# Mixture-of-experts kernel: the shared expert placed between the routed experts, and result rows fetched by the number of experts that have landed

## The chip, the cores and the metric

The kernel runs on one core of one Trainium2 chip. The metric is the device time of one execution in microseconds (us). Engines are named as the profile names them: PE is TensorE's matmul side, PEld its weight loads, DVE is VectorE, ACT is ScalarE, POOL is GpSimd, SP is SyncE, which here only issues transfers.

## The reference

Inputs are x and a context, both (8, 128, 256): B = 8 batches of T = 128 tokens with C = 256 channels. All is float32. Two layers are computed.

```python
# layer 1: a decaying scan over the tokens of each batch, on k = layernorm(x), v = context
x = x + wkv(time_decay, time_first, layernorm(x), ctx)
# layer 2: 32 routed experts, 4 per token, and one shared expert
h = rmsnorm(layernorm(x)) * norm_w                      # (1024, 256)
scores = softmax(h @ gate_w.T); topk_w, topk_ids = top_k(scores, 4); topk_w /= sum(topk_w)
for each expert e:                                       # at most 256 rows each
    g, u = split(rows_of(e) @ w13[e]); rows_out = (silu(g) * u) @ w2[e]
routed[token] += rows_out * topk_w
shared = silu(h @ shared_gate_w) * (h @ shared_up_w) @ shared_down_w
x = x + layernorm(x) + routed + shared
```

The inputs are fixed. Worked out from them with the reference: no expert gets more than 212 rows, 14 of the 32 get more than 128 and one of these more than 192. If each token's four experts are ordered from the highest number to the lowest, the lowest expert that occurs at the first place is 6, at the second 2, at the third 1, at the fourth 0.

## The kernel before, in words

**Attention stage.** A software pipeline over the 8 batches (`run` with lags per stage, L201). DVE does the scan, the quotient and the selection of the four experts per token; PE transposes and computes the gate's logits (L819) and the running row numbers (`positions`, L827 and L829); ACT and POOL do the normalisations. Each batch also has `shared_up` (L839): the gate and up products of the shared expert for this batch, eight recorded matmuls of 128 columns, which ACT copies from PSUM into `gu_all` (`shared_to_sbuf`, L459). POOL then scatters the batch's normalised rows into `rows_in` in DRAM with four indirect transfers (`scatter`, L343), one for each place k in the token's order of experts; experts are ordered from high to low. All four count on the semaphore of the batch, `scattered[b]`.

**Between the stages.** DVE and ACT finish gate times up of the shared expert for all batches at once (L468, L671); PE waits for this, then multiplies by the shared down matrix in four pieces of two batches (L859), which DVE adds to `base_all` (L685). Eight further recorded matmuls (L864) write nothing that is used. SP waits for all eight `scattered[b]` (L255) before it loads the first expert's rows (`load_rows`, L246).

**Expert loop.** Experts run from 31 down to 0; step e of the loop handles expert 31 - e. For each, SP has loaded up to 256 rows six steps ahead (`XB = 6`), PE transposes them (L870), ACT copies them to SBUF with the norm weight (L473), PE does gate and up (L883), ACT silu (L478), DVE the product (L742), PE the down product (L900), DVE the copy to SBUF (L746, semaphore `f_yo`), and POOL scatters the two halves of 128 rows to `rows_out` in DRAM (`scatter_out`, L356). PE's order in step e is: transposes of e+1, gate and up of e, down of e-1. Matmuls for rows above 128 and above 192 stand in branches. POOL waits for nothing in this loop but `f_yo`. `rows_out` has four quarters, one for each place in the token's order.

**Tail.** SP fetches the four quarters of `rows_out` back, 1 MB each (L285 for the first three, L288 for the last one in four pieces). The first is fetched when 29 experts have landed in DRAM, but SP also waits for `f_yo` of all 32 experts and issues `store_last(1)` ahead of it; the second, third and fourth need 30, 31 and 32 experts landed. For half of the batches DVE adds the weighted rows (L769), for the other half PE sums them with diagonal weights (L939) on top of `base_all` (L932); ACT copies (L499) and the output is stored (L292, L501).

```python
for r in range(K):
    sp.wait_ge(row_out[r], 32 * SETTLED if r == 0 else 32)
    if r == 0:
        sp.wait_ge(s["f_yo"], E)
        store_last(1)
```

## Time and profile before

| | |
|---|---|
| three runs | 217.66, 218.33 and 224.99 us; median 218.33 |
| the profiled execution | 218.26 us, of which the span of the program's instructions is 216.5 us |
| granted TensorE clock over the span | 0.827 |
| busy | PE 139.0 us (64%), DVE 116.7, POOL 107.1, ACT 83.1 |
| chain that ended last | PE 45%, issue 21%, DVE 17%, DMA 6% |
| attention stage | 0 to about 80 us |
| between the stages | about 80 to 92 us |
| expert loop | 92 to about 196 us |
| tail | 196 to 216.5 us |

The sum of PE's busy time says little here, since each stage has its own limit. What decides is what each stage's first and last piece of work waits for: so the chain of waits and the timeline at the seams of the stages are read beside the busy times.

### The profile page before, as it was taken

What the parts mean: (1) busy time and instruction counts of PE and PEld (TensorE: products, weight loads), DVE (VectorE), ACT (ScalarE), POOL (GpSimd) and SP (SyncE); (2) the same over time, 40 slices, a digit from 0 to 9 for tenths busy, and PEclk for the clock granted to TensorE, in tenths of its full rate; (3) what the DMA queues carried; (4) which work ended last, traced back from release to release, by engine and by line L of the source; (5) the groups of instructions that cost most, each with busy time, mean ns of one, the idle gap of its engine ahead of it and who ended that gap; (6) DMA issues with size and microseconds to landing.
All of it is one profiled execution on the core that took longest, in us unless ns stands there. A gap on an engine that the chain in (4) does not pass through costs nothing.

```text
span 216.5 us, 2803 instructions
## 1 busy us (share of the span) xinstructions
PE 139.0 (64%) x711; PEld 118.4 (55%) x711; DVE 116.7 (54%) x397; ACT 83.1 (38%) x231; POOL 107.1 (49%) x133
## 2 busy tenths in 40 slices
PE   0012347788767715879849946959598859693583
PEld 0001226577646604568639836848496848582462
DVE  1019689999996413638453823546354545241362
ACT  2020667765663332056243715545344234200002
POOL 2052011587877776004746773756375747377000
PEclk9999999656785555999976996987889976969599
DMA  5999999999993232799996533635254411015995
GB/s 150 316 350 340 340 340 348 348 366 375 372 353 126 83 118 91 208 302 317 372 355 181 167 95 84 184 102 155 75 145 116 129 55 42 16 50 156 349 328 196
DMA packets 42802, 46.50 MB, mean 215 GB/s; under 512 B 4170, under 2 KB 40726, under 8 KB 42781
## 3 DMA queue, kind: packets, MB, share of 16 engines
q1 hardware_dynamic: 37584, 37.17, 55.3%
q0 software_dynamic: 4608, 8.54, 11.3%
q10 hardware_dynamic: 588, 0.53, 0.7%
q8 instruction: 11, 0.18, 0.3%
q14 instruction: 11, 0.08, 0.1%
HBM read 27.95 MB, written 22.45 MB: 233 GB/s over the span
## 4 chain that ended last, share of the span: by engine, by line
PE 45%; issue 21%; DVE 17%; DMA 6%; ACT 4%; POOL 4%; another core or an unknown queue 1%; ACTq 0%; POOLq 0%; DVEq 0%
PE bank L883 19%; PE bank L900 9%; PE bank L870 6%; DVE S L555 4%; DMA w_all<-rows_out 3%; DMA rows_out<-w_all,pick_idx 3%; PE bank L859 3%; ACT xT L473 2%; PE bank L839 2%; DVE ND L568 2%; PE bank L939 2%; POOL rows_out L356 2%; DVE x L598 1%; PE bank L802 1%
## 5 line engine op out<-in xcount | busy, mean ns | idle before, releaser
L356 POOL DMA_INDIRECT rows_out<-w_all,pick_idx x64 | 62.6, 978 | 45.0 <-DVE w_all L746 27.3
L883 PE MATMUL bank<-xT,w_all 128*128 128x128 f32 (+2 forms) x256 | 49.3, 344 | 11.9 <-ACT xT L473 11.7
L883 PEld LDWEIGHTS bank<-xT,w_all 128*128 128x128 f32 x256 | 43.3, 224 | 14.5 <-issue 14.0
L473 ACT ACTIVATE xT<-bank,cols 128x256 f32<-128x256 f32 x64 | 26.8, 473 | 33.0 <-PE bank L870 28.0
L343 POOL DMA_INDIRECT rows_in<-n_row,slot_all x32 | 32.3, 1010 | 9.2 <-issue 9.2
L742 DVE TENSOR_TENSOR act_t<-sg,bank 128x256 f32<-128x256 f32 x32 | 13.4, 420 | 42.6 <-ACT sg L478 25.2
L900 PE MATMUL bank<-w_all,act_t 128*128 128x256 f32 x92 | 29.0, 424 | 9.1 <-issue 6.5
L746 DVE COPY w_all<-bank 128x512 f32<-128x512 f32 x32 | 22.0, 688 | 7.1 <-PE bank L900 3.8
L478 ACT ACTIVATE sg<-bank 128x256 f32<-128x256 f32 x32 | 12.3, 384 | 35.1 <-PE bank L883 30.4
L900 PEld LDWEIGHTS bank<-w_all,act_t 128*128 128x128 f32 x92 | 17.4, 212 | 12.1 <-issue 11.3
L870 PE MATMUL bank<-ident,xg 128*128 128x128 f32 x92 | 16.6, 292 | 0.1
L839 PE MATMUL bank<-hT,sgu 128*128 128x128 f32 x64 | 15.8, 426 | 0.0
L870 PEld LDWEIGHTS bank<-ident,xg 128*128 128x128 f32 x92 | 13.1, 153 | 4.5 <-issue 1.6
L334 POOL TENSOR_TENSOR rs<-ve,neg_half 128x2 f32<-128x2 f32 x8 | 5.7, 716 | 17.5 <-DVE ve L617 17.4
L839 PEld LDWEIGHTS bank<-hT,sgu 128*128 128x128 f32 x64 | 14.0, 321 | 0.0
L939 PE MATMUL bank<-w_all,v_all 128*128 128x256 f32 x32 | 9.4, 457 | 6.8 <-DMA w_all<-rows_out 6.8
L769 DVE SCALAR_TENSOR_TENSOR base_all<-w_all,base_all 128x256 f32<-128x256 f32 x16 | 6.7, 479 | 10.2 <-DMA w_all<-rows_out 10.1
L939 PEld LDWEIGHTS bank<-w_all,v_all 128*128 128x128 f32 x32 | 7.2, 232 | 9.1 <-DMA w_all<-rows_out 8.0
L802 PE MATMUL bank<-ident,Y 128*128 128x128 f32 x16 | 4.7, 390 | 10.7 <-DVE Y L592 8.3
L555 DVE TENSOR_TENSOR_SCAN S<-decay,bank 128x512 f32<-128x512 f32 x8 | 9.7, 1210 | 1.1 <-PE bank L794 1.1
L794 PE MATMUL bank<-ident,ek 128*128 128x128 f32 x16 | 4.9, 407 | 7.4 <-DVE ekv L549 7.2
L802 PEld LDWEIGHTS bank<-ident,Y 128*128 128x128 f32 x16 | 2.2, 183 | 13.0 <-DVE Y L592 10.0
(116 smaller groups left out, 193.4 us busy)
## 6 DMA issues: line engine op xcount, KB each, us to landing
w_all<-in_L_ffn_w_dram SPq DMA_DIRECT2D x12, 1024.0 KB, 9.8
rows_in<-xT SPq DMA_DIRECT2D x32, 264.0 KB, 6.4
xg<-rows_in SPq DMA_DIRECT2D x32, 264.0 KB
w_all<-rows_out SPq DMA_DIRECT2D x3, 1024.0 KB, 6.3
rows_out<-w_all,pick_idx POOLq DMA_INDIRECT x64, 6.3
w_all<-rows_out SPq DMA_DIRECT2D x4, 256.0 KB, 5.1
x_all<-in_x_dram SPq DMA_DIRECT2D x1, 768.0 KB, 5.9
v_all<-in_ctx_dram SPq DMA_DIRECT2D x1, 768.0 KB, 8.2
```

The source lines that it names most:

```text
L343: pool.indirect_dma_start(rows_in, bass.IndirectOffsetOnAxis(ap=slot_all[:, b, k:k + 1], axis=0), n_row[:, b, :], None)\
L356: pool.indirect_dma_start(rows_out, bass.IndirectOffsetOnAxis(ap=pick_idx[:, e, a:a + 1], axis=0), yo[e][:, a, :], None, bounds_check=PICK ...
L473: last = act.activation(xT[:, j, h, :], FX[j][:, h, :], ACT.Copy, scale=nw[:, h:h + 1])
L478: act.activation(sg[:, j, :], FG[j][:, 0, :], ACT.Silu).then_inc(s["f_s"], 1)
L555: dve.tensor_tensor_scan(S[:, j].rearrange("p a h t -> p (a h t)"), decay[:, :, :, :].rearrange("p a h t -> p (a h t)"), XT[j].rearrange(" ...
L742: dve.tensor_tensor(act_t[:, j, :], sg[:, j, :], FG[j][:, 1, :], ALU.mult).then_inc(s["f_a"], 1)
L746: dve.tensor_copy(yo[expert(e)], FY[e % 2]).then_inc(s["f_yo"], 1)
L839: last = nc.tensor.matmul(SGU[:, a, :], sgu[:, h, a, :], hT[:, j, h, :], start=(h == 0), stop=(h == HC - 1))
L870: last = nc.tensor.transpose(FX[j][:, h, a * P:(a + 1) * P], xg[e % XB][:, a, h * P:(h + 1) * P], ident[:, :])
L883: last = nc.tensor.matmul(FG[j][:, a, 0:slots], w13_all[:, expert(e), h, a, :], xT[:, j, h, 0:slots], start=(h == 0), stop=(h == HC - 1))
L900: return nc.tensor.matmul(FY[j][:, a, :], act_t[:, j, a * P:(a + 1) * P], w2_all[:, expert(e), :], start=True, stop=True)
L939: last = nc.tensor.matmul(FT[q], diag[:, q, r, :], G[r][:, SUMS_DVE + q, :], start=False, stop=(r == K - 1))
```

## The change: what it does

- `shared_up`, its ACT copies and `gu_all` are gone from the attention stage. The normalised, transposed rows of all batches are kept (`hT` with one place per batch), so ACT no longer waits for `shared_up` before it overwrites them.
- The shared expert is done in four pieces c of two batches with matmuls of 256 columns. For c = 0 and 1 gate, up, silu, product and down come after the attention stage, before the expert loop. For c = 2 and 3 gate and up stand in the loop at steps 10 and 14 (`SHARED_AT`), between that step's own gate and up and the down of the step before; their down products are accumulated in the tail with the other sums (batches 4 to 7 are those that PE sums). The unused matmuls of L864 are gone.
- The scatters into `rows_in` count per place k, not per batch. SP loads the rows of loop step i < 4 once places 0 to i of all batches have landed, since expert 31 - i cannot stand at a later place.
- POOL's loop of `scatter_out` gets a wait: before it issues step i it waits until step i - 2 has landed (`LANDING = 2`), and then counts `settled` up by one. SP fetches quarter r when `settled` reaches a number worked out on the chip: 32 minus the lowest expert at that place, at least 20. With these inputs that is 26, 30 and 31 for the first three quarters; the last waits for 32. The wait for `f_yo` of all experts ahead of the first fetch is gone from SP.
- `store_last(1)` is issued by ACT after the loop. A few small DVE operations (`fits`, `last_all`, `late_all`, the overflow flags) move from before the loop to after step 1, and the reduction across partitions carries five columns, not one. POOL reads the overflow flag after the loop, not before it.

```diff
-SETTLED = E - K + 1
+SETTLED_MIN = E // 2 + 4
+LANDING = 2
-SHARED_AFTER = 5
+SHARED_AT = (10, 14)
@@ sync
-            for b in range(B):
-                sp.wait_ge(scattered[b], 16 * K)
             for i in range(XB):
+                if i < K:
+                    sp.wait_ge(scattered[i], 16 * B)
                 load_rows(i)
...
+            sp.wait_ge(s["settled_at_done"], 1)
+            complete = [sp.value_load(settled_at[0:1, r:r + 1], min_val=SETTLED_MIN, max_val=E) for r in range(K - 1)]
             for r in range(K):
-                sp.wait_ge(row_out[r], 32 * SETTLED if r == 0 else 32)
+                sp.wait_ge(s["settled"], complete[r] if r < K - 1 else E)
                 if r == 0:
-                    sp.wait_ge(s["f_yo"], E)
-                    store_last(1)
                     sp.wait_ge(s["fixed"], fixes)
@@ gpsimd
+            def settle(i):
+                pool.wait_ge(row_out[i % K], 32 * (i // K + 1))
+                pool.sem_inc(s["settled"], 1)
+            for i in range(E):
+                if i >= LANDING:
+                    settle(i - LANDING)
+                scatter_out(i, expert(i))
+            for i in range(E - LANDING, E):
+                settle(i)
@@ scalar
-            def shared_to_sbuf(b, j):
-                act.wait_ge(s["gu_ready"], b + 1)
-                act.activation(gu_all[:, :, b, :], SGU, ACT.Copy).then_inc(s["gu_done"], 1)
+            def shared_silu(c):
+                act.wait_ge(s["sh_g"], c + 1)
+                if c < 2:
+                    act.activation(sg[:, c, :], FG[c][:, 0, :], ACT.Silu).then_inc(s["sh_s"], 1)
+                else:
+                    act.activation(act_s[:, c - 2, :], SG[c - 2][:, 0, :], ACT.Silu).then_inc(s["sh_s"], 1)
...
                 silu(e, e % 2)
+                if e in SHARED_AT:
+                    shared_silu(2 + SHARED_AT.index(e))
@@ vector
+                dve.tensor_scalar(settled_at[:, :], slot_top[:, 0:K], float(E), float(SETTLED_MIN), ALU.add, ALU.max)\
+                    .then_inc(s["settled_at_done"], 1)
             for e in range(E):
                 gated(e, e % 2)
+                if e in SHARED_AT:
+                    shared_gated(2 + SHARED_AT.index(e))
...
+                if e == 1:
+                    late_picks()
@@ tensor
-            run([(3, shared_up), (2, normed_to_channels), (1, to_tokens), (3, positions), (-1, to_channels), (2, logits)])
+            run([(2, normed_to_channels), (1, to_tokens), (3, positions), (-1, to_channels), (2, logits)])
...
+            def shared_gate_up(c):
+                GU = FG[c] if c < 2 else SG[c - 2]
+                for a in range(2):
+                    for h in range(HC):
+                        last = nc.tensor.matmul(GU[:, a, :].rearrange("p (b t) -> p b t", b=2), sgu[:, h, a, :],
+                                                hT[:, 2 * c:2 * c + 2, h, :], start=(h == 0), stop=(h == HC - 1))
+                last.then_inc(s["sh_g"], 1)
+            for c in range(2):
+                shared_gate_up(c)
+            for c in range(2):
+                pe.wait_ge(s["sh_a"], c + 1)
                 for a in range(2):
-                    last = nc.tensor.matmul(FY[c % 2][:, a, :], sg_all[:, 2 * c + a, :], sdn[:, :], start=True, stop=True)
+                    last = nc.tensor.matmul(FY[c][:, a, :], act_t[:, c, a * P:(a + 1) * P], sdn[:, :], start=True, stop=True)
                 last.then_inc(s["sh_y"], 1)
-            for j in range(2):
-                for a in range(2):
-                    nc.tensor.matmul(FG[j][:, a, :], sg_all[:, a, :], sdn[:, :], start=True, stop=True)
...
                     gate_up(e, e % 2, second(e), third(e))
+                if e in SHARED_AT:
+                    shared_gate_up(2 + SHARED_AT.index(e))
                 if e:
                     down(e - 1, (e - 1) % 2, second(e - 1))
...
                 nc.tensor.matmul(FT[q], ident[:, :], base_all[:, SUMS_DVE + q, :], start=True, stop=False)
+                nc.tensor.matmul(FT[q], act_s[:, q // 2, q % 2 * T:(q % 2 + 1) * T], sdn[:, :], start=False, stop=False)
```

## Rows read from the trace of the kernel before

**Rows 1.** Busy time per stretch: start:end, length, us busy per engine, clock, DMA.

```profile
core 0: us, PE busy (x) PEld busy (x) DVE busy (x) ACT busy (x) POOL busy (x), PEclk, DMA share, GB/s
40.00:63.00 23.00, 16.81 (x89) 14.15 (x89) 22.29 (x86) 15.29 (x49) 18.33 (x20) 0.65 1.08 369
80.00:86.00 6.00, 2.19 (x5) 1.83 (x6) 1.73 (x4) 2.47 (x3) 4.63 (x5) 0.50 0.26 93
86.00:92.00 6.00, 5.10 (x20) 3.65 (x19) 3.33 (x9) 0.00 (x0) 0.00 (x0) 0.91 0.66 198
92.00:196.00 104.00, 83.00 (x447) 73.20 (x448) 51.02 (x168) 42.44 (x112) 59.89 (x62) 0.87 0.50 153
203.00:211.00 8.00, 7.17 (x25) 5.50 (x25) 4.85 (x13) 0.00 (x0) 0.00 (x0) 0.78 1.05 343
```

**Rows 2.** Costliest groups: busy, mean ns of one, idle before them and what ended it.

```profile
L343 POOL DMA_INDIRECT rows_in<-n_row,slot_all x32 | 32.3, 1010 | 9.2 <-issue 9.2
```

**Rows 3.** Chain of work that ended last, at the seam: start, length, engine and line.

```profile
73.83 1.87 PE bank L839 x8
75.95 3.23 issue
...
79.58 4.23 issue
83.81 3.64 PE bank L859 x8
88.22 1.99 PE bank L859 x8
90.21 1.73 PE bank L864 x8
92.06 0.66 PE bank L870 x4
```

**Rows 4.** Timeline of the seam: DVE, the last batch's scatters, and SP's row loads.

```profile
78.93 0.19 DVE L650 TENSOR_TENSOR slots<-bank,slot 128x32 f32<-128x32 f32 x1 [3.43 <-remote]
80.59 0.96 POOL L343 DMA_INDIRECT rows_in<-n_row,slot_all  x1 [0.31 <-issue]
84.89 0.96 POOL L343 DMA_INDIRECT rows_in<-n_row,slot_all  x1 [0.30 <-issue]
87.41 5.81 SPq L246 DMA_DIRECT2D xg<-rows_in  x7
```

**Rows 5.** DMA issues: size of each and median us from issue to landing.

```profile
x_all<-in_x_dram SPq DMA_DIRECT2D x1, 256.0 KB, 2.7
rows_out<-w_all,pick_idx POOLq DMA_INDIRECT x64, 6.3
```

**Rows 6.** Timeline, POOL's scatters of loop step 28 and the last one.

```profile
189.90 0.97 POOL L356 DMA_INDIRECT rows_out<-w_all,pick_idx  x1 [3.34 <-DVE w_all L746]
191.18 0.98 POOL L356 DMA_INDIRECT rows_out<-w_all,pick_idx  x1 [0.30 <-DVE w_all L746]
199.01 0.98 POOL L356 DMA_INDIRECT rows_out<-w_all,pick_idx  x1 [0.31 <-issue]
```

**Rows 7.** Packets of DMA queues: 191.4 to 192.7 us, then 99.5 to 104.3 us.

```profile
q0 software_dynamic: 48, 0.12, 27.4%
q1 hardware_dynamic: 1460, 1.47, 99.0%
```

**Rows 8.** Queue q1 from 197.9 to 200.8 us, q0's packets from 200.8 to 205.1 us.

```profile
q1 hardware_dynamic: 764, 0.78, 83.8%
q0 software_dynamic: 144, 0.14, 9.6%
```

**Rows 9.** Timeline of the tail: DVE's last copy, SP's fetches, ACT's first copy.

```profile
194.83 0.69 DVE L746 COPY w_all<-bank 128x512 f32<-128x512 f32 x1 [0.43 <-issue]
...
196.15 6.91 SPq L285 DMA_DIRECT2D w_all<-rows_out  x3
211.49 0.38 ACT L499 ACTIVATE x_all<-bank 128x256 f32<-128x256 f32 x1 [18.43 <-PE bank L939]
```

More of the change, by code:

```diff
@@ L123, in xattn_moe @@
         n_row = sb("n_row", [P, B, RW])
-        hT = sb("hT", [P, 2, HC, T])
+        hT = sb("hT", [P, B, HC, T])
+        act_s = sb("act_s", [P, B // 4, 2 * T])
         top8 = sb("top8", [P, B, 8])
@@ L166, in xattn_moe @@
         FG = [bank[2 + j][:, :].rearrange("p (a s) -> p a s", a=2) for j in range(2)]
+        SG = [bank[6 + q][:, :].rearrange("p (a s) -> p a s", a=2) for q in range(2)]
         FT = [bank[q][:, 0:C] for q in (6, 7, 0, 1)]
@@ L363, in _ @@
             flag = pool.value_load(overflow[0:1, 0:1], min_val=0, max_val=1)
-            for i in range(E):
-                scatter_out(i, expert(i))
             with pool.If(flag != 0):
@@ L681, in _ @@
                     .then_inc(s["big_done"], 1)
-            for c in range(B // 2):
-                dve.wait_ge(s["sh_y"], c + 1)
-                dve.wait_ge(s["base_ready"], 2 * c + 2)
-                dve.tensor_tensor(base_all[:, 2 * c:2 * c + 2, :], base_all[:, 2 * c:2 * c + 2, :], FY[c % 2],
-                                  ALU.add).then_inc(s["sh_b"], 1)
             dve.wait_ge(s["slot_ready"], B)
@@ L746, in rows_out_to_sbuf @@
                 dve.tensor_copy(yo[expert(e)], FY[e % 2]).then_inc(s["f_yo"], 1)
+            for c in range(2):
+                shared_gated(c)
+            for c in range(2):
+                shared_sum(c)
             for e in range(AHEAD):
@@ L818, in logits @@
                 for h in range(HC):
-                    last = nc.tensor.matmul(LG, hT[:, j, h, :], gwT[:, h, :], start=(h == 0), stop=(h == HC - 1))
+                    last = nc.tensor.matmul(LG, hT[:, b, h, :], gwT[:, h, :], start=(h == 0), stop=(h == HC - 1))
                 last.then_inc(s["lg_ready"], 1)
```

113 lines of the change are left out of this document (57 added, 56 removed).

## The prediction, as it was put on record

> **What bounds the kernel now.** I read the busy time per stretch first, then the chain of waits and the timeline at the two seams, then the DMA queues around POOL's scatters.
>
> In the attention stage DVE is busy 22.29 of 23 us and POOL 18.33 us [rows 1]. POOL's busy time leaves out 0.3 us ahead of every scatter (9.2 us for 32) [rows 2]; the 20 instructions in that stretch make about 18.33 + 16 x 0.3 = 23.1 us. DVE and POOL are both full; PE, at 16.81, is not.
>
> The last batch's four scatters start at 80.59 us and end with one at 84.89; SP issues the first load of rows at 87.41, since it waits for all of them [rows 4]. PE starts the first transposes only at 92.06, and what holds it then is not the load: it runs the shared expert's down products from 83.81 and the unused matmuls until 91.94 [rows 3]. Before that it stands still for 4.23 us until DVE and ACT have made the shared activations.
>
> In the expert loop PE is busy 83.00 of 104 us, DVE and ACT half of it, POOL 59.89 [rows 1]. The loop is PE's.
>
> In the tail the last three of the four 1 MB fetches and the last scatters share the DMA engines: from 203 to 211 us the DMA share is above 1, at 343 GB/s [rows 1]. ACT's first copy follows at 211.49 [rows 9]. The tail is a queue of bytes.
>
> **The terms**, against the profiled execution's 218.26 us: a span of 216.5 and 1.76 around it. It is 0.07 us from the median of the three runs, 218.33, so one number serves for both.
>
> *Attention stage: 0.* The eight recorded matmuls per batch (1.87 us each time [rows 3]) and an ACT copy go, but DVE and POOL set the pace [rows 1, 2]. POOL never waits ahead of a scatter, so the last one starts at 84.89 as before. If this is wrong it is by a gain of under 1 us.
>
> *Seam between the stages: -5.6.* After: PE can go on with the new gate and up as soon as its totals are done at 79.58 [rows 3]. For c = 0 and 1 that is 16 recorded matmuls of 256 columns. Eight such (L859) took 3.64 us at a granted clock of 0.50, the level of 1.2 GHz, and 1.99 us mostly at full clock, 2.4 GHz [rows 1, 3]. Before, PE became dense at 83.81 and ran at full clock in the second batch of L859; so I take the first eight at 3.6 and the second at 2.0: 85.2. Silu and product of piece 1 take about 0.8 us; the two downs are four recorded matmuls each, 1.0 us each: the first lies beside the silu, the second ends at about 87.1. Row loads: place 0 of all batches is complete with the scatter of 80.59. The old seam shows 84.89 to 87.41, 2.5 us, from issue to SP's reaction [rows 4]; so SP loads at 83.1, and a 256 KB load took 2.7 us to land [rows 5]: 85.8, ahead of PE. The loop starts at 87.1 instead of 92.06, -5.0. There is more in it: DVE's last row numbers came at 78.93 after 3.43 us of idling [rows 4], though PE's recorded matmuls were over at 75.95 [rows 3]; they had stood right behind the `shared_up` that goes. If that idling goes too, PE is done by 84 to 85 and the load at 85.8 decides: -6.3. I take -5.6, the middle. The bound on the other side: all at the low clock, 79.6 + 7.3 + 3.6 = 90.5 with the second silu partly hidden, so -1.6 to -2.3. Loads for steps 1 to 5 follow at most 1.3 us apart until 87.4 as before, and PE needs more than 1.3 us per step, so they stay hidden.
>
> *Two insertions in the loop: +3.2.* Each is eight recorded matmuls of 256 columns: 1.99 at full clock, 3.64 at the low one [rows 3]. Both together: 4.0 to 7.3 if nothing hides them, 0 if they fall into the 21 us in which PE is idle [rows 1]. The mean clock of the loop is 0.87, so mostly the full price; PE is busy 80% of the time, so I let a fifth of 4.0 hide. ACT and DVE get one more instruction per insertion, under 0.5 us each, on engines that idle half the time.
>
> *Tail: -2.0.* The first quarter is fetched once 26 experts have landed, ten or more us before the loop's end, with its 1 MB out of the queue: at 343 GB/s that is 3.1 us less. But the next fetch starts later than the first one did: `settled` reaches 30 only when POOL has issued step 30's scatters, which stand ahead of that count; the last scatter started at 199.01 [rows 6], step 30's second one two scatters of 1.28 us before, 196.45, ending at 197.4, where the first fetch went out at 196.15 [rows 9]. So 1.2 us is given back: -1.9, and -2.0 with the store of last rows off SP. The ends: 0 if the last scatter's landing decides, -3.1 if the whole MB counts. The shared down products added to PE (eight recorded matmuls, 2 us) lie in its wait for the fetches; without that wait they would cost their 2 us.
>
> *Steps by which POOL tells SP: +0.3.* A landing now goes through a POOL wait and a count before SP hears of it; the 0.3 us between POOL's instructions [rows 2] is the nearest row. The reduction, the late DVE operations and ACT's store lie beside the loop: DVE idles half of it, ACT waits for the tail's first sum until 211.49 [rows 9]. If DVE had no such room, they would cost about 1 us.
>
> *Waits on POOL for landings: 0.* Behind each wait stands the scatter of step i, and behind that only the fetches; PE never waits for POOL. Step 28's second scatter started at 191.18, and the software queue's 48 packets of the first one (189.90) all fall between 191.4 and 192.7 [rows 6, 7]: at most 2.8 us from start to landed. Two scatters of 1.28 us stand between a step's last scatter and the wait for it, so this wait costs nearly nothing. Under the weight loads it does: from 99.5 to 104.3 us only the hardware queue moved bytes [rows 7], though POOL was already issuing. There the landing takes 5 us and more and POOL falls behind, but it has 104 - 59.9 - 62 x 0.3 = 25.5 us free in the loop to catch up [rows 1, 2].
>
> Sum: 218.3 - 5.6 + 3.2 - 2.0 + 0.3 = **214.2 us**.
>
> **The rivals.**
>
> *The insertions are free* (0.20). PE's idle time comes in stretches, and matmuls that are ready could fill them. Against it: PE's order is fixed, and these stand ahead of a down product that is mostly ready. With the seam at -6.3: 218.3 - 6.3 + 0 - 2.0 + 0.3 = 210.3.
>
> *The seam gives little, the insertions cost in full* (0.20). The granted clock was 0.50 all through 80 to 86 us [rows 1], and nothing in this trace shows PE dense at that place. With -2.3 and two insertions at 4.0 and a tail of -1.5: 218.3 - 2.3 + 4.0 - 1.5 + 0.3 = 218.8; with one of them at low clock 220.4.
>
> *POOL's waits become the bound* (0.05, the slower side). The page gives 6.3 us from issue to landing for the scatters to `rows_out` [rows 5]. If that held throughout, two steps would take POOL 6.3 + 0.3 + 1.28 = 7.9 us, 3.95 per expert. From a first scatter at 94.5 us, 31 steps end at 217 and the last one starts at 218.3, where it was 199.01: 218.3 + 19.3 - 2.0 = 235.6. It decides where the mean landing is above 5 us, because two experts take 6.6 us of the loop. Against it: the 2.8 us above; the 6.3 belongs to scatters behind fetches, where the hardware queue alone ran from 197.9 and q0's packets came after 200.8 [rows 8]. The Trainium skill, DMA: Bandwidth & Descriptors, section on the anatomy of one DMA on the SWDGE path, fits 2.0 us plus the bytes at 436 GB/s; for 128 KB that is 2.3 us as an estimate, and by it this rival is dead; the trace agrees in the quiet stretch, not in the crowded ones.
>
> *The early fetch buys nothing* (0.07): the change doesn't do what it says, because the last quarter still waits for the last scatter, which lands behind the fetches 6.3 us after 199.01 [rows 5, 6], at 205.3, as now. Then the tail term is 0: 216.2. Against it: the last quarter's bytes queue behind the third's until about 206 in any case. The same page of the Trainium skill, in its section on queues, rings and completion order, says that each DMA engine takes turns between its queues packet by packet; by that the last scatter would land near 201.5 and this rival would fall. The trace does not agree: q0 moved nothing for 2.9 us while q1 ran [rows 8].
>
> **Numbers.** The forecast has 0.48. Its own range is 212 to 217, from the terms' ends. The range 210.0 to 219.5 reaches to the second and third case and leaves out the slow rival, the low-clock end of the third and the lower part of the free one. About 2% (4.4 us) is what a measurement of this kernel can tell from no change: below 213.9 it is faster. The first rival nearly all, two fifths of the forecast: 0.41. Slower: the POOL rival and the end of the third case: 0.07. Within 2%: 0.52.
>
> **What the new profile would show.** Right: the first transposes of the loop at 86 to 88 us; SP's first load near 83; from first transpose to last `f_yo` 3 us more than now's 103.5 (92.06 to 195.52 [rows 3, 9]); first fetch near step 27, the other three after the loop; ACT's first copy 2 us sooner after the last `f_yo` than now, where it is 16 us (195.52 to 211.49); POOL idle, not waiting, ahead of most scatters after step 8. Wrong: the clock at 0.5 until 87 or later, a loop longer by over 5 us or not longer at all, POOL's scatters 3.9 us per step apart, or the last fetch going out as late after the last `f_yo` as it does now.

## The result, and the profile after

The changed kernel takes **224.31 us** in the median of 10 runs (221.91 to 225.66) beside 218.94 us for the kernel before in 10 runs on the same chip (215.75 to 224.99): 1.029 of it, interval 1.0225 to 1.0352. It is slower, by about 5.4 us; the prediction was 214.2, with 0.07 for slower. Medians here and below are over all executions; a ratio to the kernel before, with its 95% interval, leaves out the executions that ran slower than the rest, and where too few are left none is given.

The profiled execution took 227.05 us, against 218.26 before. It is 2.7 us above its kernel's median, so the stretches below add up to 8.8 us, not to 5.4. From its page (busy us and share; PEclk is the granted clock in tenths per fortieth of the span):

```profile
span 225.3 us, 2751 instructions
PE 134.6 (60%) x671; PEld 111.2 (49%) x671; DVE 115.0 (51%) x401; ACT 81.6 (36%) x226; POOL 106.9 (47%) x133
PEclk9999999999999997559999966959999959999698
L353 POOL DMA_INDIRECT rows_out<-w_all,pick_idx x64 | 62.8, 982 | 50.9 <-DVE w_all L772 27.1
```

PE has 4.4 us less to do, its clock is higher over the span (0.914, before 0.827), and the program is longer. So the loss is in waits. To place it I set four moments beside each other that exist in both kernels: the first scatter to `rows_in`, DVE's copy of the first and of the last expert's result, and ACT's first copy. The timeline of after (start, duration, engine, line; in brackets the idle time before it):

```profile
42.53 1.31 POOL L340 DMA_INDIRECT rows_in<-n_row,slot_all  x1 [0.21 <-issue]
102.31 0.69 DVE L772 COPY w_all<-bank 128x512 f32<-128x512 f32 x1
200.84 0.69 DVE L772 COPY w_all<-bank 128x512 f32<-128x512 f32 x1 [0.60 <-PE bank L928]
217.85 0.38 ACT L511 ACTIVATE x_all<-bank 128x256 f32<-128x256 f32 x1 [18.78 <-PE bank L971]
```

And the two of them that the rows of before did not have, from its timeline:

```profile
40.60 1.31 POOL L343 DMA_INDIRECT rows_in<-n_row,slot_all  x1 [0.21 <-issue]
98.07 0.69 DVE L746 COPY w_all<-bank 128x512 f32<-128x512 f32 x1 [0.32 <-PE bank L900]
```

| stretch | before | after | difference | forecast |
|---|---|---|---|---|
| start to first scatter | 40.60 | 42.53 | +1.93 | 0 |
| first scatter to first result (seam) | 57.47 | 59.78 | +2.3 | -5.6 |
| first to last result (loop) | 96.76 | 98.53 | +1.8 | +3.2 |
| last result to ACT's first copy (tail) | 16.66 [rows 9] | 17.01 | +0.3 | -2.0 (+0.3 for the hop) |
| ACT's first copy to the end of the span | 5.0 | 7.45 | +2.4 | 0 |

The first row is chance: in the profiles of the 18 experiments the first scatter starts anywhere between 40.0 and 43.1 us, whatever the edit. The changed kernel was profiled twice more, on other chips (e5 and e18 below, 225.47 and 224.71 us). Against the same profile of before they have +2.1 and +0.8 in the seam, +1.3 and +3.5 in the loop, -0.2 and +0.4 in the tail, and +2.9 and +2.2 at the end. The tail's zero and the end repeat; the sizes in the seam and the loop change from execution to execution.

Against the forecast three rows speak: the seam, the tail, and an end that my sum did not have at all.

**The seam.** The timeline of after:

```profile
78.75 6.27 PE L879 MATMUL bank<-hT,sgu 128*128 128x256 f32 x16
85.38 10.01 SPq L245 DMA_DIRECT2D xg<-rows_in  x7
86.22 0.38 ACT L470 ACTIVATE sg<-bank 128x256 f32<-128x256 f32 x1 [5.46 <-PE bank L879]
86.73 0.96 POOL L340 DMA_INDIRECT rows_in<-n_row,slot_all  x1 [0.30 <-issue]
87.12 1.85 PE L891 MATMUL bank<-sdn,act_t 128*128 128x256 f32 x4 [2.09 <-DVE act_t L707]
89.81 0.38 ACT L470 ACTIVATE sg<-bank 128x256 f32<-128x256 f32 x1 [3.20 <-remote]
90.70 2.07 PE L891 MATMUL bank<-sdn,act_t 128*128 128x256 f32 x4 [1.73 <-DVE act_t L707]
93.90 1.53 PE L898 MATMUL bank<-ident,xg 128*128 128x128 f32 x6 [1.13 <-issue]
```

SP's first row load stands ahead of the last scatter (85.38 and 86.73), as the change wants; before it was 2.5 us behind it [rows 4]. But PE is not ready for rows. ACT gets the first gate and up result at 86.22, where I had 83.2 (85.1 with the late start of 1.93), the second at 89.81. Then, between the last down and the first transposes, stands a gap. PE's sequencer loads four registers there, the flags that say which experts have over 128 and over 192 rows (columns: operation, count, duration min/median/max in ns, start of the first and of the last; first after, then before):

```profile
L939 PEldq TENSOR_LOAD <-big x4: 301/309/497, 90.8 to 93.0; - x4
L939 PEldq FUSED_REGOPS  x4: 146/148/160, 91.4 to 93.4; - x4
```
```profile
L911 PEldq TENSOR_LOAD <-big x4: 297/306/497, 89.0 to 91.2; - x4
L911 PEldq FUSED_REGOPS  x4: 146/148/160, 89.5 to 91.5; - x4
```

Each load, with the register operations behind it, takes 0.7 us, 2.8 us together. Before they ran beside PE's queued shared downs and the unused matmuls (88.22 to 91.94 [rows 3]), and so cost nothing. After there is less queued: PE's last down was dispatched at 90.70 and ran for 2.07 us, the loads end at 93.6. PE stands idle for 1.13 us.

The clock falls with it. Stretches of 4 us in after (us busy, then clock, DMA share, GB/s):

```profile
90.00:94.00 4.00, 2.17 (x5) 1.28 (x6) 2.14 (x7) 0.19 (x1) 0.27 (x1) 0.50 0.82 231
94.00:98.00 4.00, 2.86 (x10) 2.46 (x11) 0.49 (x4) 1.57 (x4) 0.12 (x1) 0.50 0.59 171
98.00:102.00 4.00, 4.00 (x19) 3.83 (x19) 1.03 (x5) 1.61 (x4) 0.00 (x0) 0.62 0.92 285
```

The first expert's step runs at 1.2 GHz: from the first transposes to the first result 8.4 us (93.90 to 102.31), before 6.0 (92.06 to 98.07).

**The tail and the end.** SP's fetches:

```profile
191.53 18.56 SPq L283 DMA_DIRECT2D w_all<-rows_out  x3
211.06 2.08 SPq L286 DMA_DIRECT2D w_all<-rows_out  x4
```

The first one is 9.3 us ahead of the last result, as forecast. But the last one, at 211.06, follows the last result's copy (200.84) by 10.2 us; before it was 10.3 (194.83 to 205.13). The chain of waits shows why:

```profile
204.31 5.36 DMA rows_out<-w_all,pick_idx
209.66 0.02 issue
209.69 0.03 POOLq L361
209.71 0.02 issue
209.73 5.62 DMA w_all<-rows_out
215.35 0.04 issue
```

The second 1 MB fetch goes out at 204.6, 0.3 us behind this scatter, and the scatter then takes 5.36 us to land, and the third fetch waits for that. POOL's last scatter starts at 206.86, 6.0 us after the last result's copy, where before it was 4.2 (194.83 to 199.01); its landing is counted 4.1 us later, where before it took 6.1. One makes up for the other. Behind ACT's copies comes the second surprise. These are the instructions at the end of the program, for after and then for before:

```profile
L43 POOLq DRAIN  x1: 7984/7984/7984, 217.1 to 217.1; - x1
L43 SPq DRAIN  x1: 7/7/7, 221.4 to 221.4; - x1
L43 ACTq DRAIN  x1: 8/8/8, 222.6 to 222.6; - x1
L43 ACTq EVENT_SEMAPHORE  x1: 17/17/17, 225.2 to 225.2; - x1
```
```profile
L42 POOLq DRAIN  x1: 12015/12015/12015, 197.1 to 197.1; - x1
L42 ACTq DRAIN  x1: 8/8/8, 216.3 to 216.3; - x1
L42 ACTq EVENT_SEMAPHORE  x1: 17/17/17, 216.5 to 216.5; - x1
```

In both kernels POOL's drain takes 8 to 12 us. Before it starts at 197.1 and is over long before ACT is done. After, POOL first waits for the last landing (211.0), reads the overflow flag (0.5 us) and branches over the large `If`:

```profile
L373 POOLq COMPARE_BRANCH  x1: 57/57/57, 212.0 to 212.0; - x1
```

From this branch to the drain it takes 5.1 us, and the drain ends at 225.05, 2.4 us after the last other engine. Of these 5.1 us the trace shows one packet of an instruction queue (8 KB) among 1739 of the fetches. That agrees with what the Trainium skill says in Runtime: NRT & Kernel Launch, section on instruction fetch mechanics: a taken branch to a place outside the window that is loaded has to wait until the code there has come by DMA. No run here shows that this packet is what POOL waited for.

### The profile page after: what moved, and what is told of

Its sections match the earlier page's. It is cut to its first block, busy times and chain, and to the rows that moved or that the text cites. A ratio compares the mean times of both kernels' runs of the same rounds, so it can differ in the third digit from the quotient of the medians.

```text
span 225.3 us, 2751 instructions
## 1 busy us (share of the span) xinstructions
PE 134.6 (60%) x671; PEld 111.2 (49%) x671; DVE 115.0 (51%) x401; ACT 81.6 (36%) x226; POOL 106.9 (47%) x133
## 3 DMA queue, kind: packets, MB, share of 16 engines
q0 software_dynamic: 4608, 8.54, 10.7%
## 4 chain that ended last, share of the span: by engine, by line
PE 42%; issue 19%; POOL 12%; DVE 9%; another core or an unknown queue 6%; DMA 5%; ACT 4%; ACTq 0%; POOLq 0%; DVEq 0%
PE bank L911 18%; PE bank L928 8%; POOL rows_in L340 7%; PE bank L898 5%; PE bank L879 4%; DMA w_all<-rows_out 2%; DMA rows_out<-w_all,pick_idx 2%; POOL rows_out L353 2%; PE bank L971 2%; DVE S L568 2%; ACT xT L480 2%; POOL rs L331 1%; PE bank L891 1%; DVE st L527 1%
## 5 line engine op out<-in xcount | busy, mean ns | idle before, releaser
L911 PE MATMUL bank<-xT,w_all 128*128 128x128 f32 (+2 forms) x256 | 47.5, 336 | 11.8 <-ACT xT L480 11.0
L911 PEld LDWEIGHTS bank<-xT,w_all 128*128 128x128 f32 x256 | 41.5, 219 | 15.1 <-issue 14.8
L768 DVE TENSOR_TENSOR act_t<-sg,bank 128x256 f32<-128x256 f32 x32 | 13.4, 419 | 48.2 <-ACT sg L485 33.4
L928 PE MATMUL bank<-w_all,act_t 128*128 128x256 f32 x92 | 27.8, 411 | 10.7 <-issue 6.1
L928 PEld LDWEIGHTS bank<-w_all,act_t 128*128 128x128 f32 x92 | 16.6, 202 | 13.9 <-issue 13.0
L898 PE MATMUL bank<-ident,xg 128*128 128x128 f32 x92 | 17.1, 299 | 1.1 <-issue 1.1
L844 PE MATMUL bank<-ident,n_row 128*128 128x128 f32 x16 | 5.5, 448 | 16.0 <-ACT n_row L447 16.0
L836 PE MATMUL bank<-ident,Y 128*128 128x128 f32 x16 | 5.5, 445 | 10.2 <-DVE Y L605 10.2
L879 PE MATMUL bank<-hT,sgu 128*128 128x256 f32 x32 | 11.3, 522 | 0.0
L844 PEld LDWEIGHTS bank<-ident,n_row 128*128 128x128 f32 x16 | 2.3, 204 | 17.4 <-ACT n_row L447 17.4
L828 PE MATMUL bank<-ident,ek 128*128 128x128 f32 x16 | 5.4, 439 | 7.2 <-DVE ekv L562 7.2
```

Of the source, the lines that this page charges most:

```text
L768: dve.tensor_tensor(act_t[:, j, :], sg[:, j, :], FG[j][:, 1, :], ALU.mult).then_inc(s["f_a"], 1)
L879: last = nc.tensor.matmul(GU[:, a, :].rearrange("p (b t) -> p b t", b=2), sgu[:, h, a, :], hT[:, 2 * c:2 * c + 2, h, :], start=(h == 0), s ...
L898: last = nc.tensor.transpose(FX[j][:, h, a * P:(a + 1) * P], xg[e % XB][:, a, h * P:(h + 1) * P], ident[:, :])
L911: last = nc.tensor.matmul(FG[j][:, a, 0:slots], w13_all[:, expert(e), h, a, :], xT[:, j, h, 0:slots], start=(h == 0), stop=(h == HC - 1))
L928: return nc.tensor.matmul(FY[j][:, a, :], act_t[:, j, a * P:(a + 1) * P], w2_all[:, expert(e), :], start=True, stop=True)
```

## The experiments

Each kernel was timed beside the kernel before on its chip; the chips differ, so medians are compared within a group. The executions of one kernel lie 3 to 11 us apart. From that scatter a difference between two kernels is uncertain by about 1.5 us with 12 runs each and by 2 to 3 us with 4 to 6 each (twice the standard error of the difference of the means). Of the differences between two of these kernels only e5 - e7, e6 - e8, e5 - e8 and e16 - e14 are clear of it; every other one is a direction at best.

### First group: which part of the change (before: 224.90 us, 19 runs)

**e1, old tail.** The changed kernel, with the fetches, waits and POOL's loop of before:

```diff
-                sp.wait_ge(s["settled"], complete[r] if r < K - 1 else E)
+                sp.wait_ge(row_out[r], 32 * SETTLED if r == 0 else 32)
                 if r == 0:
+                    sp.wait_ge(s["f_yo"], E)
@@ gpsimd
-                if i >= LANDING:
-                    settle(i - LANDING)
...
-            for i in range(E - LANDING, E):
-                settle(i)
```

> The changed kernel (about 1.029 of the kernel before, +6 us) with the tail of the kernel before: POOL does not wait for landings, the four quarters of the result rows are fetched on the old conditions. Theory T (the tail costs: POOL waits for landings, the fetches go out later): 3 us or more come back, ratio 1.015 or less, and POOL's last scatter starts 3.5 us after DVE's last copy, as before, not 5.3. Theory S (the seam costs: the loop starts as late as before and at the low clock) and theory I (the two insertions in the loop cost more than their matmuls): the ratio stays within 0.005 of 1.029. Had my forecast of the tail been right (-1.7 us), it would rise to 1.037.

Measured 222.77 us, ratio 1.001 (0.995 to 1.007).

**e2, no insertions.** The gate and up, silu, product and down of pieces 2 and 3 are left out.

```diff
-                if e in SHARED_AT:
-                    shared_gate_up(2 + SHARED_AT.index(e))
```

> The changed kernel without the shared expert for batches 4 to 7: no gate and up at loop steps 10 and 14, no silu and product for them, no down product in the tail. Theory I: 4 to 8 us come back, ratio 0.99 to 1.01. Theory S or T: no more than the 3 to 4 us that the matmuls take at full clock, ratio 1.012 to 1.018; if they lay in PE's idle time, 1.025 or more. My forecast had 3.2 us for the pair.

Measured 223.82 us, ratio 1.004 (0.999 to 1.010).

**e3, PE kept busy through the seam** with three blocks of eight unused calls of 256 columns, before each shared down and before the flags are loaded. (Two of PE's waits, for `nd_done` and `col0_done`, also move ahead of the gate and up; these still start 36.5 us after the first scatter, as in e18.)

```diff
+            def keep_warm(n):
+                for m in range(n):
+                    nc.tensor.matmul(bank[m % 2][:, 0:C], hT[:, 0, 0, :], sdn[:, :], start=True, stop=True)
```

> The changed kernel with 24 unused fp32 matmuls of 256 columns (48 recorded ones), eight while PE waits for the first shared product, eight while it waits for the second, eight before the loop. Theory S, clock part: in the changed kernel the clock is at 0.5 from 87.4 to 101 us and the loop's first three steps take 13.3 us where they took 10.8; here the clock stays at 1.0 from the seam on, the steps take under 11.5 us, and the total falls by 1.5 to 3 us in spite of up to 2 us of unused matmuls on the path. Theory T or I: the total stays or rises by up to 3 us for the added matmuls.

Measured 230.62 us, ratio 1.036 (1.026 to 1.045). The clock was 1.0 at the loop's start and the first three steps took 11.5 us as in before, but the loop started at 98.81, 58.8 us after the first scatter (after 51.4): the unused work cost more than it gave.

**e4, new tail only.** The kernel before with `settled`, the landing waits, the new fetch conditions, the reduction over five columns, ACT's store and POOL's late flag; the shared expert and the row loads as before.

> The kernel before with only the new tail: POOL waits for the landing of step i - 2 before it issues step i, quarters are fetched by the count of settled experts, ACT stores the last rows. My forecast: -1.7 us, ratio 0.992. Theory T: +2 to +4 us, ratio 1.01 to 1.02. Theory S and I: about 0, 0.995 to 1.003.

Measured 225.56 us, ratio 1.015 (1.003 to 1.026). POOL's drain starts at 216.5 and ends 3 us after ACT is done, as in after.

What follows: the new tail, which I had put down for -2.0, doesn't give it (e4 is 0.7 us above before by the medians, 3.3 by the ratio). The profile of e4 doesn't put the whole of this into the tail: beside the profile of before, on another chip, its first result comes 4.4 us later after the first scatter (61.8 against 57.5), its loop is 2.0 us longer, its tail 0.9 shorter, its end 3.0 longer. The seam and the insertions together, which I had at -2.4, give 2.1 by the medians of e1 and nothing by the ratio. The changed kernel itself did not run in this group; e2, with the new tail, comes out at 1.004 as well, so the group doesn't tell the tail from the insertions. The third group sees them again.

### Second group: the end and the flags (before: 219.01 us, 13 runs)

**e5, the changed kernel again.**

> The changed kernel as it is, on the same chip as the next three, so that they can be held against it and not only against the kernel before. If the slowdown belongs to the kernel and not to the chip on which it was first timed: ratio 1.02 to 1.04 against before. If a good part of it was that chip: under 1.015.

Measured 225.91 us, ratio 1.037 (1.023 to 1.051).

**e6, ScalarE counts the last two landings.**

```diff
@@ gpsimd
-            for i in range(E - LANDING, E):
-                settle(i)
@@ scalar
+            act.wait_ge(s["settled"], E - LANDING)
+            for i in range(E - LANDING, E):
+                act.wait_ge(row_out[i % K], 32 * (i // K + 1))
+                act.sem_inc(s["settled"], 1)
```

> The changed kernel, but the last two landings are waited for and counted by ScalarE and no longer by POOL, so that POOL has nothing to wait for behind its last scatter. Theory END (POOL's last waits put its branch over the large If and its drain behind everything else: the other engines were done at 222.64 and POOL's drain ended at 225.05): 2.3 to 3 us less than the changed kernel, 1.010 to 1.014 of it, the stretch from ScalarE's first copy to the end back from 7.4 to 5.0 us. Rival (the drain is not what the end waits for, another engine's end comes as late): no difference, under 0.5 us.

Measured 224.99 us, ratio 1.036 (1.024 to 1.049). The end of its trace:

```profile
L43 POOLq DRAIN  x1: 7983/7983/7983, 209.4 to 209.4; - x1
L43 ACTq DRAIN  x1: 8/8/8, 221.6 to 221.6; - x1
```

The drain is over at 217.4, 4 us ahead of ACT's, and from ACT's first copy (216.78) to the end of the span (221.8) it is 5.0 us again. The mechanism is shown, and all profiles agree: in the nine with POOL's last waits (after, e2 to e5, e7, e16 to e18) POOL's drain is the last to end and this stretch takes 5.5 to 8.0 us; in the eleven without them ACT is last and it takes 5.0 to 5.1. Its price in the median is 0.9 us, less than the 2.4 in the profile and than the 2.3 expected; with four runs each the median can't tell the two apart.

**e7, flags loaded early**, while PE waits for ACT anyway:

```diff
             for c in range(2):
                 shared_gate_up(c)
+            pe.wait_ge(s["big_done"], 1)
+            flags = [[pe.value_load(big[0:1, m, g:g + 1], min_val=0, max_val=(1 << BITS) - 1) for g in range(E // BITS)]
+                     for m in range(2)]
             for c in range(2):
                 pe.wait_ge(s["sh_a"], c + 1)
```

The loads and the wait for `big_done` are gone from where they stood.

> The changed kernel, but TensorE loads the four values of the overflow flags between the shared gate/up and the shared down of batches 0 to 3, where it waits for ScalarE anyway, and no longer between the last shared down and the first expert's transposes. Theory FLAGS (the loop start was held by these four loads, 90.81 to 93.65, and by nothing else): the loop starts up to 2.8 us earlier, the time falls by 2 to 2.8 us, 0.9 to 1.3% of the changed kernel. Rival SEAM (the rows, the tables or the clock's low stretch hold it as well): the loop start moves by less than 1 us, or moves and is given back within the first steps, and the time by under 0.5 us.

Measured 222.11 us, ratio 1.012 (0.999 to 1.025): 3.8 us less than e5.

**e8, both edits.**

> Both of the two edits together. If both theories hold they add up, since one acts before the loop and one behind it: 4.5 to 5.8 us less than the changed kernel, ratio to the kernel before about 1.000 to 1.008. If only END holds: 2.3 to 3 us less, as that edit alone.

Measured 221.36 us, ratio 1.023 (1.010 to 1.036): 4.5 us less than e5, 3.6 less than e6, 0.8 less than e7. The ratio stands above that of e7 and not under it, so between these two nothing is decided.

### Third group: with the old tail (before: 220.56 us, 17 runs)

**e9, the kernel of e1 again.**

> The changed kernel with the fetches, waits and counts of the old tail, a second time, as the reference for the next three. If its first result holds: ratio 0.995 to 1.01 against before, so the new tail is what makes the changed kernel slower.

Measured 222.23 us.

**e10, old tail and the flags early** (the edits of e1 and e7):

> Old tail, and TensorE's four loads of overflow flags moved between the shared gate/up and the shared down. With the new tail the same edit took 3.8 us off the median (225.91 to 222.11). Theory FLAGS: 2 to 4 us less than the kernel with the old tail alone, ratio to before 0.98 to 0.99, faster than both kernels. Rival (the difference there was scatter between few runs): under 1 us.

Measured 219.13 us, 3.1 less than e9; ratio 1.003 (0.988 to 1.018), not the 0.98 to 0.99 expected. Its seam, from the timeline of DVE and the stretches:

```profile
96.91 0.69 DVE L771 COPY w_all<-bank 128x512 f32<-128x512 f32 x1 [0.32 <-PE bank L930]
```
```profile
90.00:94.00 4.00, 2.71 (x16) 2.23 (x15) 2.03 (x8) 1.57 (x4) 0.39 (x1) 0.91 0.84 234
94.00:98.00 4.00, 3.97 (x29) 3.60 (x28) 2.34 (x9) 2.33 (x6) 0.00 (x0) 1.00 1.04 344
98.00:102.00 4.00, 3.86 (x27) 3.28 (x25) 3.73 (x20) 2.45 (x6) 2.98 (x3) 1.00 1.04 336
```

From the first scatter (40.89) to the first result it is 56.0 us, in after 59.8. 90.93 is the first transpose, so 1.3 us of the 3.8 lie ahead of the loop (50.0 from the first scatter, in after 51.4) and 2.4 in the first step, which is back at 6.0 us with the clock at 1.0. This is one execution, and the fastest of twelve (214.40 us): the profile of the same kernel in e13 has 57.9 us for the 56.0, with the loop's start at 52.0.

**e11, old tail without the insertions** (as e2):

> Old tail, and the shared expert of batches 4 to 7 left out altogether (no gate/up, silu, product or down of pieces 2 and 3), so its time is read as that of the loop without the two insertions. Theory PRICE (the insertions cost 4.0 us at full clock and a fifth hides): 2.5 to 4 us less than the kernel with the old tail. Rival FREE (they fall into TensorE's idle time in the loop): under 1 us less. Rival DEAR (they cost low-clock prices or bring stalls): 5 us and more.

Measured 221.06 us, 1.2 less than e9; ratio 1.016 (0.995 to 1.038). It lies between FREE (under 1) and PRICE (2.5 to 4), and with six runs each it excludes neither.

**e12, old tail and the old row waits.**

```diff
+            for i in range(K):
+                sp.wait_ge(scattered[i], 16 * B)
             for i in range(XB):
-                if i < K:
-                    sp.wait_ge(scattered[i], 16 * B)
                 load_rows(i)
```

> Old tail, and SP again waits for all scatters before it loads the first rows; what is left of the change is the way of the shared expert. Theory (the rows came at 88 and would come at 90 to 91 without the early load, TensorE is ready for them only at 93.9): no difference to the kernel with the old tail, under 0.7 us. Rival (the first transposes or the loads of steps 1 to 5 wait for rows): 1 to 2 us more.

Measured 222.20 us, the same as e9; ratio 1.020 (1.002 to 1.038). SP's first load went out at 88.56, in e9 at 83.22; counted from the first scatter it is 3.9 us later (46.7 against 42.8), and no cost is seen. PE starts the first transposes 51.4 us after the first scatter in both.

### Fourth group: what is wrong with the new tail (before: 224.29 us, 35 runs; 12 runs each)

**e13, the kernel of e10 again.**

> Old tail with the early loads of the overflow flags, the fastest kernel so far (219.13 us where before had 220.56), as the reference for the next three, which all have the same seam and loop and differ from it in the tail alone. If it is truly faster than the kernel before: ratio 0.985 to 0.998.

Measured 223.56 us, ratio 0.992 (0.984 to 0.999).

**e14, the kernel of e8 again.**

> The same seam, but the new tail, with the last two landings counted by ScalarE, so that POOL's drain is not at the end. Theory END ONLY (POOL's last waits are all that is wrong with the new tail, and its early fetch is worth the 2 us forecast): 1 to 2 us less than with the old tail. Rival EARLY FETCH HURTS (the 1 MB fetch in the loop and the counting cost more than they give): 1 to 3 us more than with the old tail.

Measured 222.81 us, ratio 0.998 (0.994 to 1.002).

**e15, as e14 but with the first fetch late:**

```diff
                 if r == 0:
+                    sp.wait_ge(s["f_yo"], E)
```

> As the kernel with the new tail and ScalarE's counting, but SP also waits for the last expert's result before the first fetch, as the kernel before did: POOL's landing waits stay, the early fetch goes. If the early fetch is what costs: 1 to 3 us less, level with the old tail. If POOL's landing waits and counts cost: as with the new tail. If the early fetch gives its 2 us and the waits cost 3 or more: 2 us more than with the new tail.

Measured 223.92 us, ratio 1.000 (0.995 to 1.005).

**e16, the kernel of e7 again.**

> As the kernel with the new tail and early loads of the flags, but POOL counts the last two landings again, as in the changed kernel. Theory END: 2 to 3 us more than with ScalarE's counting. In the first comparison the medians were only 0.8 to 0.9 us apart (225.91 and 224.99, 222.11 and 221.36), with few runs; if that is the truth, part of what POOL's drain cost is lost again elsewhere in the tail.

Measured 224.61 us, ratio 1.002 (0.996 to 1.007).

So e16 - e14 = 1.8 us is the price of POOL's drain at the end; e15 - e14 = 1.1, inside the scatter, is the best estimate of what the early fetch gives; and the new tail without the drain stands 0.75 under the old one by medians (e14 - e13) and 0.7% over it by the ratios. Neither END ONLY nor EARLY FETCH HURTS: the two tails are level within what this measures.

### Fifth group: the unused matmuls (before: 224.38 us, 11 runs; 6 runs each)

**e17, the eight unused recorded matmuls put back** behind the last shared down:

```diff
+            for j in range(2):
+                for a in range(2):
+                    nc.tensor.matmul(FG[j][:, a, :], act_t[:, 0, a * P:(a + 1) * P], sdn[:, :], start=True, stop=True)
             pe.wait_ge(s["nd_done"], 2 * B)
             pe.wait_ge(s["big_done"], 1)
```

> The changed kernel with the eight unused recorded matmuls (four calls) of the kernel before put back behind the last shared down, so that TensorE has work in its queue while its sequencer loads the flags. Theory CLOCK (the removal of these matmuls let TensorE stand still for 1 to 3 us ahead of the loop, and the granted clock was 0.5 until 101 us): the clock is back at 1.0 by about 96 us, the first three steps take 11.5 to 12 us and no longer 14.0, the start of the loop stays within 1 us, and the time falls by 1.5 to 2.5 us. Rival (the clock is held down by the weak work before it, or the low stretch is made good later): the first three steps stay at 14 us, or the time stays within 0.7 us.

**e18, the changed kernel a third time.**

> The changed kernel as it is, on the same chip as the kernel with the unused matmuls put back, as its reference. Ratio to before between 1.01 and 1.04, as in the two earlier comparisons.

Measured 226.44 us for e17 and 224.80 for e18; before has 224.38, so e18 is at 1.002 of it by the medians, not at the 1.01 to 1.04 expected. The stretches of e17 and DVE's first copy:

```profile
90.00:94.00 4.00, 4.00 (x14) 3.29 (x13) 1.90 (x6) 0.00 (x0) 0.39 (x1) 0.69 0.67 198
94.00:98.00 4.00, 2.71 (x19) 2.27 (x18) 0.40 (x3) 1.61 (x5) 0.00 (x0) 1.00 0.47 132
```
```profile
100.22 0.69 DVE L772 COPY w_all<-bank 128x512 f32<-128x512 f32 x1 [0.20 <-PE bank L931]
```

The clock is back by 94 us and the first step takes 6.0 us (94.25 to 100.22), as CLOCK says. But the loop starts 1.6 us later than in e18, measured from the first scatter (53.6 against 51.95), and the median is 1.6 us worse, not 1.5 to 2.5 better. In the profile of e18 the first step took 6.3 us by itself, so there was little to gain there. The rival holds for the time: in neither try (e3, e17) did it pay to keep the clock up with work that nobody needs. To take the loads out of the way did, in the two pairs of the second group.

## Why the prediction was wrong, point by point

**Attention stage, 0: right.** From the first scatter to the last batch's last one it is 44.2 us (42.53 to 86.73), before 44.3 (40.60 to 84.89), although PE had fewer matmuls. DVE and POOL set the pace.

**Seam, -5.6: this is the step that failed most.** It came out at +2.3, 7.9 us worse. The row loads did what I wrote: SP's first at 85.38, which is 83.45 with the 1.93 us of late start taken off; the forecast was 83.1. But that was never the bound: e12 loads 3.9 us later and the loop starts at the same moment. Counted from the first scatter, the forecast had the second gate and up result at 44.6 us (85.2) and the loop's start at 46.5 (87.1); after has them at 47.3 and 51.4. So the 7.9 us are 2.7 for the late result, 1.1 because the second down runs at the low clock (2.07 us, where I had 1.0), 1.1 of idle PE while the flags are loaded, 2.4 in the first step, and 0.6 that I had added for idling ahead of it all. What I missed:

- The results, the largest piece. The gate and up matmuls of both pieces stand in the trace at a clock of 1.0 and end at 85.0; ACT had the first result at 86.22, some 4 us after the middle of the block (81.9), and the second at 89.81, 4.8 us after its end. This isn't chance: in all 18 profiles with the shared expert's new way the second result reaches ACT 47.2 to 47.5 us after the first scatter, also in e15, where PE began the gate and up 1.0 us later. That is 3.0 to 3.4 us after POOL's last scatter to `rows_in` starts. Only the first result moves: in after it is 3.6 us ahead of the second, in e7, e8 and e10 1.5, and in e18 both come at once:

```profile
87.71 0.66 ACT L470 ACTIVATE sg<-bank 128x256 f32<-128x256 f32 x2 [8.98 <-remote]
88.61 3.78 PE L891 MATMUL bank<-sdn,act_t 128*128 128x256 f32 x8 [5.32 <-DVE act_t L707]
```

  I had no reason to expect this, and none of the runs explains it; no experiment moved the scatters. The Trainium skill says in Perfetto Trace Analysis, section on TensorE's instructions, that a matmul's recorded end is computed from its size and not observed; the traces here agree, since in them a consumer often starts microseconds after the recorded end of what it waited for.
- The register loads. My sum went from the second down straight to the loop's start. In before the chain of waits goes through the unused matmuls [rows 3], and hides that the sequencer was loading flags beneath them. Moving the loads took 3.1 to 3.8 us off the median in three pairs (e7 - e5, e8 - e6, e10 - e9). The profiles account for less, and show when the loads matter. Where the two results come apart and the flags are late (after, e2, e5, e6, e9, e11, e12) the loop starts 51.3 to 51.6 us after the first scatter; with early flags (e7, e8, e10) it is 50.0 to 50.3. Where both results come at once, PE has 3.7 to 3.8 us of downs in its queue and the loads hide beneath them: 51.9 to 52.0, with the flags late (e1, e18) or early (e13 to e16).
- The clock. I took the bound "all at the low clock" for the gate and up alone, and these ran at 1.0 (80 to 86 us); the low stretch came behind them (0.50 from 90 to 98). What the thin spell costs stands behind it, in the second down and in the first step: 2.4 us there. It isn't there in each execution, and not for the flags alone: with late flags the first three steps took 12 us in e1 and e18, and 13.5 to 14.6 in after, e2, e5, e6, e9, e11 and e12; with early flags 11.5 to 12.0 in e7, e10, e13, e15 and e16, but 13.4 in e8 and e14.

**Insertions, +3.2: probably too dear.** The best estimate is 1.2 us (e9 - e11), and its uncertainty, 2.6 us, reaches both 0 and 3.2. If it holds, PE's idle time in the loop hid 2.8 of the 4.0 us, not a fifth: I had taken the share of idle time (a fifth) for the share that hides, though 21 us of it [rows 1] stood against 4.0 of work. In the profile the rest of the loop grew by 1.8 us, but that says nothing by itself: from the third to the last result the 20 profiles lie between 88.6 and 98.2 us, and the two without insertions stand at 88.6 (e11) and 96.5 (e2).

**Tail, -2.0 and +0.3: the size failed, and a step was missing.** The early fetch is worth about 1.1 us (e15 - e14), not the 3.1 less 1.2 that I had. The profiles say the same: from the last result's copy to the last fetch it is 9.6 us in the mean of the twelve with the early fetch (7.7 to 11.5) and 10.7 in the eight without (9.7 to 11.9). I had written myself what would show it wrong: the last fetch goes out as late after the last result as before, 10.2 us against 10.3 in the first two profiles. What the first quarter leaves free in the queue is not on the path; the path is last scatters, landings behind the second fetch, third and fourth fetch.

**The end of the program, absent from the sum: +0.8 to +1.8 by the medians (clear of the scatter only in e16 - e14), in the profiles +2.2 to +2.9.** I asked who stands behind POOL's waits and answered "only the fetches". The end of POOL's own program stands behind them. The change moves both the last waits and the flag's branch behind the last landing, and so the branch and the drain, which no path had shown before because they lay beside the tail.

**The rivals.** POOL's landing waits did not become the bound: in the whole loop POOL waited for a landing five times, 5.6 us together. This is from the view of its scatters, what its idle time ended with:

```profile
  DVE w_all L772: 27.1, 8
  issue: 18.1, 51
  DMA rows_out<-w_all,pick_idx: 5.6, 5
```

"The seam gives little" came nearest, for another reason than its low clock; with the insertions nearly free, as the first rival had it, and a tail worth nothing.

**What stays open.** With the flags and the drain mended the kernel of e8 and e14 is still 2.4 us above the kernel before on one chip and 1.5 below it on another. The gap between the two medians depends on the chip. Before had medians of 218.94, 219.01, 220.56, 224.29, 224.38 and 224.90 us on the chips used, the changed kernel 224.31, 225.91 and 224.80: where before is at 219 the change loses 5 to 7 us, on a chip where before takes 224.4 it loses 0.4. On that last chip the fastest executions are still 3.3 us apart (219.77 and 223.04), so a part of this may lie in which executions were drawn and not in the chip. Why before gains from a better chip and the changed kernel doesn't, no run here tells. And the loop isn't the same with and without POOL's landing waits, by the times between DVE's copies of successive results: in 12 of the 13 profiles with them (after, e2 to e8, e14 to e18) the longest step is one of steps 11 to 14, at 8.6 to 16.5 us (in e2 it is step 18, 10.7); in the seven without (before, e1, e9 to e13) no step takes more than 7.3. From the third to the last result the first have 94.8 us in the mean, the second 92.1. In these long steps results of PE come late while POOL waits for nothing and PE stands recorded as done; how a landing wait on POOL could bring that about was not found, and e14 against e13 shows no price for it in the medians. The insertions are not needed for it: e4 has none, and its step 11 takes 10.0 us. The landing waits weren't tried alone.

**The best version**: old tail, flags early (e10, e13). 219.13 against 220.56 and 223.56 against 224.29, with ratios of 1.003 (0.988 to 1.018) and 0.992 (0.984 to 0.999). That is level with the kernel before or up to 1.6% faster. So the shared expert's new way is worth at most 1 to 2 us by the medians, and only once the flags are out of its way.

## What to carry to other kernels

Work that is removed may have been the cover of something else: before counting its time as gained, look at the engine's sequencer in that stretch (register loads, branches), and at the clock of the work behind it. A wait that is put on an engine "where it costs nothing" also delays the end of that engine's program, and on POOL a drain of 8 to 12 us and a branch over much code stand there: let another engine do the last waits. And a transfer sent early frees the path only if the transfers that end last get earlier by it.

## What the hardware showed that I had not expected

- POOL's drain after a loop of indirect transfers takes 7.98 us when it starts late and 12.0 us when it starts at 197.1; every other engine's takes 0.01 to 0.9 in the same two traces.
- From a taken branch over a large `If` to POOL's next instruction: 5.1 us (212.0 to 217.1), in the middle of 1 MB fetches.
- A register load on PE's sequencer takes 0.7 us with the register operations behind it; four in a row stop the dispatch for 2.8 us, which costs nothing where PE has as much work in its queue.
- A result of TensorE reached ACT 4.8 us after the recorded end of the last matmul, at a fixed 47.2 to 47.5 us after the first scatter in 18 profiles. The cause is open.
- An indirect scatter of 128 rows that lands in at most 2.8 us in a quiet stretch [rows 6, 7] took 5.36 us when a 1 MB fetch was issued 0.3 us behind it, and 6.2 in before (196.45 to 202.68), where the fetch stood 0.3 us ahead.
